# First graph layer of a four-layer GNN kernel: gather matmuls by pairs with alternating row halves, own share made ahead of the gather, degrees turned back by two-column matmuls, late weights in three loads, last tile weighed on VectorE

**Profiler page.** How to read it: one execution, slowest core, us unless ns; L and a number is a source line. 1 busy time by engine, 2 the same in 40 slices (tenths; PEclk the granted TensorE clock), 3 DMA queues, 4 the chain that set the end, 5 groups by cost and what they waited for, 6 DMA issues and landing times.

```text
span 224.9 us, 6599 instructions; the slowest of 8 cores (223.2 to 224.9 us)
## 1 busy us (share of the span) xinstructions
PE 207.0 (92%) x2397; PEld 148.8 (66%) x2397; DVE 165.8 (74%) x421; ACT 118.0 (52%) x321; POOL 32.6 (14%) x65
## 2 busy tenths in 40 slices
PE   7899999999889999999899998998899987999891
PEld 7675566776776766666598886777655534678560
DVE  2685986889577988768895777889775778757561
ACT  2542280445259546026454789999866556674300
POOL 6150447497204000000000000000000000000000
PEclk9999999999999999999999999999999999999999
DMA  5835647000000992000000000000049700000001
GB/s 151 247 115 207 204 128 243 3 0 3 0 1 3 181 146 50 0 3 3 3 6 0 3 0 3 6 0 3 0 162 277 310 3 3 0 0 3 0 6 54
DMA packets 2341, 14.22 MB, mean 63 GB/s; under 512 B 256, under 2 KB 512, under 8 KB 1024
## 3 DMA queue, kind: packets, MB, share of 16 engines
q1 hardware_dynamic: 2160, 11.64, 16.1%
q0 software_dynamic: 144, 2.10, 5.6%
HBM read 15.57 MB, written 0.26 MB: 70 GB/s over the span
## 4 chain that ended last, share of the span: by engine, by line
PE 62%; DMA 12%; DVE 11%; issue 6%; ACT 5%; SPq 1%; DVEq 0%; ACTq 0%
DMA adjT<-adj_t 12%; PE ps L1117 10%; PE ps L1432 5%; PE ps L1795 4%; PE ps L1843 4%; PE ps L676 4%; PE ps L1893 3%; PE ps L1459 3%; PE ps L1333 3%; PE ps L1832 3%; ACT adjM L1574 2%; DVE picks L2022 2%; PE ps L290 2%; PE ps L1823 2%; PE ps L1476 2%
## 5 line engine op out<-in xcount | busy, mean ns | idle before, releaser
L1574 ACT ACTIVATE adjM<-ps,nmax 128x128 f32<-128x128 f32 x64 | 22.7, 381 | 2.1 <-DVE nmax L1659 2.1
L1117 PE MATMUL ps<-adjT,hn 128*64 128x256 f32 x192 | 21.8, 382 | 0.0
L1117 PEld LDWEIGHTS ps<-adjT,hn 128*64 128x64 f32 x192 | 13.3, 137 | 7.4 <-issue 1.0
L179 PE MATMUL ps<-ones 128*128 128x128 f32 x86 | 14.5, 317 | 1.5 <-POOL ones L469 1.5
L179 PEld LDWEIGHTS ps<-ones 128*128 128x128 f32 x86 | 12.8, 226 | 3.0 <-issue 2.9
L1574 ACT ACTIVATION_READ_ACCUMULATOR adjM<-ps,nmax 128x1 f32 x64 | 14.2, 223 | 0.0
L1476 PE MATMUL ps<-ident,adjM 128*128 128x128 f32 x64 | 9.8, 278 | 3.6 <-DVE adjM L1667 3.6
L506 POOL TENSOR_TENSOR dd<-dd,beta 128x640 f32<-128x640 f32 x8 | 10.9, 1371 | 14.6 <-DVE dd L924 14.6
L1343 ACT ACTIVATE picks<-ps,w_s 128x512 f32<-128x512 f32 x16 | 10.2, 685 | 5.3 <-PE ps L1333 5.3
L1351 DVE SCALAR_TENSOR_TENSOR picks<-picks 128x512 f32<-128x512 f32 x16 | 10.4, 688 | 3.4 <-PE ps L1795 3.4
L1659 DVE TENSOR_REDUCE nmax<-ps 128x4 f32<-128x512 f32 x16 | 10.9, 686 | 2.3 <-PE ps L1465 2.3
(11 more groups left out here) (337 smaller groups left out, 481.0 us busy)
## 6 DMA issues: line engine op xcount, KB each, us to landing
adjT<-adj_t SPq DMA_DIRECT2D x8, 1024.0 KB, 8.4
adj<-adj_n POOLq DMA_DIRECT2D x1, 2048.0 KB, 17.2
w_s<-w SPq DMA_DIRECT2D x1, 1701.0 KB, 9.6
w_s<-w SPq DMA_DIRECT2D x1, 448.5 KB, 8.0
w_s<-w SPq DMA_DIRECT2D x1, 260.0 KB, 4.1
xs<-x SPq DMA_DIRECT2D x1, 256.0 KB, 3.1
w_s<-w SPq DMA_DIRECT2D x1, 256.0 KB, 4.5
out<-adj SPq DMA_DIRECT2D x2, 128.0 KB, 2.4
```

The costliest lines, as they stand in the source:

```text
L179: nc.tensor.matmul(bank[b][:, 0:P], ones[:, :], ones[:, :], start=True, stop=True)
L1117: mm = nc.tensor.matmul(hid_in[a][half(par), :], hn[:, q, :], adjT[:, q, at:at + HALF // 2], start=False, stop=q == T - 1, skip_group_chec ...
L1574: nc.scalar.activation(Pb[:, s % 2, par, i, :], bank[2 * (s % 2) + par][:, i * COLS:(i + 1) * COLS], ACT.Exp, bias=top_g[:, s, par, i:i + ...
```

**Old kernel.**

| | before |
|---|---|
| time, median of 3 runs | 226.24 us (225.87 to 227.31) |
| time of the profiled execution | 226.44 us, span 224.9 us on the slowest core |
| busy, share of the span: PE | 207.0 us, 92% |
| PEld | 148.8 us, 66% |
| DVE | 165.8 us, 74% |
| ACT | 118.0 us, 52% |
| POOL | 32.6 us, 14% |
| mean granted clock of the 8 cores | 0.995 to 1.0 |

**Computes.**

```python
h = x @ W
s = leaky_relu(h @ a_node, 0.2)
alpha = softmax(where(H.T > 0, s, NEG))                  # hyperedge over its nodes
agg = einsum('ben,bnf->bef', alpha, h)
beta = sigmoid((h @ a_gn)[:, None, :] + (agg @ a_ge)[:, :, None])
all_he = elu(beta[..., None] * h[:, None, :, :] + (1.0 - beta[..., None]) * agg[:, :, None, :])
deg = maximum(adj.sum(-1), 1.0)[:, None]
industry = einsum('nm,bmf->bnf', adj / deg, x @ W_ind)
coefs1 = softmax(where(H > 0, attn_scores(elu(agg)), NEG))   # node over its hyperedges
g = einsum('bne,benf->bnf', coefs1, all_he)
pair = stack([industry, g], axis=2)
out = einsum('bnk,bnkf->bnf', softmax(attn_scores(pair)), pair)
```

**Patch.**

- `gathered` now fills both tiles of a pair, and its matmuls alternate between the upper and the lower row half; it waits for `taken` of both tiles of the pair before.
- GpSimd's `own_share` multiplies the node's own row by beta, which needs no gather; VectorE's `taken` multiplies the gathered rows by 1 - beta out of PSUM into `zz`, and `shifted` adds the two from SBUF. `diff` and `blend` are gone; rings are 4 deep, not 3.
- The degrees, 4 partial rows of them, are added and turned by 8 matmuls with two columns of the identity each, in place of 4 transposes and an addition.
- `w1` comes in three loads, one after another, and `b2_rep` is made by ScalarE.
- VectorE weighs tile 7. Three `unread` products are left out, and several steps stand in another order on TensorE, VectorE and ScalarE.

```diff
@@ -50,6 +50,8 @@
                wh_t=HEADS * P, wh=HEADS * HID, w_out=HEADS * F, bh=HEADS)
+W1_FIRST = 5 * P + 2 + 3 * F
+W1_TURNED = W1_FIRST + HEADS * P
...
@@ -458,8 +461,12 @@
                     eng.wait_ge(adj_in[i], 16)
-                eng.dma_start(w1_s[:, :], w1).then_inc(w1_in, 16)
-                for s in (x_in, w0a_in, h_in, w0_in, w1_in):
+                eng.dma_start(w1_s[:, 0:W1_FIRST], w1[:, 0:W1_FIRST]).then_inc(w1_in, 16)
+                eng.wait_ge(w1_in, 16)
+                eng.dma_start(w["wh_t"], w1[:, W1_FIRST:W1_TURNED]).then_inc(wh_t_in, 16)
+                eng.wait_ge(wh_t_in, 16)
+                eng.dma_start(w1_s[:, W1_TURNED:], w1[:, W1_TURNED:]).then_inc(wh_in, 16)
+                for s in (x_in, w0a_in, h_in, w0_in, wh_in):
                     eng.wait_ge(s, 16)
@@ -501,11 +508,12 @@
                 eng.wait_ge(k_["beta"], 1)
-                def blend(t):
-                    eng.wait_ge(k_["diff"], t + 1)
-                    nc.gpsimd.tensor_tensor(dd[:, t % RING, :, :], dd[:, t % RING, :, :],
+                def own_share(t):
+                    if t >= RING:
+                        eng.wait_ge(k_["z"], t - RING + 1)
+                    nc.gpsimd.tensor_tensor(own[:, t % RING, :, :], hW[:, t, 0:F].unsqueeze(1).to_broadcast([P, SLOTS, F]),
                                             beta[:, t, :].unsqueeze(2).to_broadcast([P, SLOTS, F]), ALU.mult)\
-                        .then_inc(k_["blended"], 1)
+                        .then_inc(k_["own_share"], 1)
...
@@ -513,15 +521,14 @@
                         .then_inc(k_["weighed"], 1)
-                for t in range(4):
-                    blend(t)
+                eng.wait_ge(k_["proj_s"], 6)
+                for t in range(T - 1):
+                    own_share(t)
                 weigh(0)
                 weigh(1)
-                for t in range(4, T):
-                    blend(t)
-                    weigh(t - 2)
-                weigh(T - 2)
-                weigh(T - 1)
+                own_share(T - 1)
+                for t in range(2, T - 1):
+                    weigh(t)
             FIRST_CONST, CONSTS = 5, 7 + 2 + 1 + SLOTS + 3
@@ -609,15 +616,16 @@
-                def gathered(t):
-                    tt, par = divmod(t, 2)
-                    if t >= 2:
-                        eng.wait_ge(k_["z"], t - 1)
+                def gathered(tt):
+
+                    if tt >= 1:
+                        eng.wait_ge(k_["taken"], 2 * tt)
                     for k in range(SLOTS):
-                        dst = bank[2 * par + k // 5][:, k % 5 * F:(k % 5 + 1) * F]
                         for j in range(3):
-                            mm = nc.tensor.matmul(dst, sel[half(par), k, columns_of(tt)], G[half(par), j, 0:F],
-                                                  start=j == 0, stop=j == 2)
+                            for par in range(2):
+                                dst = bank[2 * par + k // 5][:, k % 5 * F:(k % 5 + 1) * F]
+                                mm = nc.tensor.matmul(dst, sel[half(par), k, columns_of(tt)], G[half(par), j, 0:F],
+                                                      start=j == 0, stop=j == 2)
                     mm.then_inc(k_["gathered"], 1)
@@ -627,13 +635,12 @@
                 neighbours(1)
-                gathered(0)
                 eng.wait_ge(k_["heT_v"], 1)
...
                 eng.wait_ge(k_["small_gv"], 2)
+                gathered(0)
                 eng.wait_ge(k_["flags"], 1)
-                gathered(1)
                 need = more_flag(eng)
@@ -641,22 +648,24 @@
                 neighbours(2)
-                gathered(2)
+                gathered(1)
                 degrees(2)
...
                 slot_scores(1).then_inc(k_["small_s"], 1)
+                neighbours(3)
+                degrees(3)
+                neighbours(4)
+                eng.wait_ge(k_["deg_out"], 1)
+                for tt in range(TT):
+                    for a in range(CHUNK):
+                        mm = nc.tensor.matmul(bank[5][:, 2 * tt:2 * tt + 2], deg4[:, columns_of(tt)],
+                                              ident[:, 2 * a * 32:2 * (a + 1) * 32:32], start=a == 0, stop=a == CHUNK - 1)
+                mm.then_inc(k_["deg_t"], 1)
+                gathered(2)
+                neighbours(5)
+                if_more(eng, need, more_tensor)
                 gathered(3)
-                degrees(3)
-                neighbours(3)
-                gathered(4)
-                eng.wait_ge(k_["deg_out"], 1)
-                transpose_back(bank[5], deg4).then_inc(k_["deg_t"], 1)
-                neighbours(4)
-                neighbours(5)
-                unread(3, 6)
-                if_more(eng, need, more_tensor)
-                gathered(5)
-                eng.wait_ge(k_["deg_n"], 1)
+                eng.wait_ge(k_["deg_n"], 2)
                 for j in range(T):
@@ -668,7 +677,9 @@
                         eng.wait_ge(k_["gT"], tt - 1)
-                    eng.wait_ge(k_["weighed"], 2 * tt + 2)
+                    eng.wait_ge(k_["weighed"], min(2 * tt + 2, T - 1))
+                    if tt == TT - 1:
+                        eng.wait_ge(k_["last_weighed"], 1)
                     b = bank[(6, 5)[tt % 2]]
@@ -679,12 +690,10 @@
                 summed(0)
-                gathered(6)
                 eng.wait_ge(k_["ind_out"], 1)
...
                                      start=True, stop=True).then_inc(k_["ind_pre"], 1)
-                gathered(7)
                 eng.wait_ge(k_["rdeg_s"], 1)
@@ -728,7 +737,8 @@
                 eng.wait_ge(w1_in, 16)
-                eng.wait_ge(k_["z"], T)
+                eng.wait_ge(wh_t_in, 16)
+                eng.wait_ge(k_["taken"], T)
                 squared(range(0, 2))
@@ -792,11 +802,12 @@
                 slot_exp(2)
+                slot_exp(3)
                 if_more(eng, need, more_scalar)
...
                 nc.scalar.activation(rdegT[:, :], bank[5], ACT.Copy).then_inc(k_["rdeg_s"], 1)
-                slot_exp(3)
                 slot_exp(4)
+                slot_exp(5)
...
@@ -819,11 +830,12 @@
                         .then_inc(k_["ind_tanh"], 1)
-                slot_exp(5)
+                eng.wait_ge(w1_in, 16)
+                nc.scalar.activation(b2_rep[:, :], ones[:, :], ACT.Copy, scale=w["b2"]).then_inc(k_["b2"], 1)
+                slot_exp(6)
                 group_out(1)
+                slot_exp(7)
                 group_tanh(0)
-                slot_exp(6)
-                slot_exp(7)
                 share(0)
@@ -917,20 +929,18 @@
-                def diff(t):
-                    eng.wait_ge(k_["gathered"], t + 1)
-                    if t >= RING:
-                        eng.wait_ge(k_["z"], t - RING + 1)
-                    nc.vector.tensor_tensor(
-                        by_bank(dd, t % RING), hW[:, t, 0:F].unsqueeze(1).unsqueeze(1).to_broadcast([P, 2, 5, F]),
-                        slots_of(t), ALU.subtract).then_inc(k_["diff"], 1)
-
-                def shifted(t):
-                    eng.wait_ge(k_["blended"], t + 1)
+                def taken(t):
+                    eng.wait_ge(k_["gathered"], t // 2 + 1)
                     if t >= RING:
                         eng.wait_ge(k_["elu"], t - RING + 1)
-                    nc.vector.scalar_tensor_tensor(by_bank(zz, t % RING), by_bank(dd, t % RING), 1.0, slots_of(t),
-                                                   ALU.add, ALU.add).then_inc(k_["z"], 1)
+                    share = rest[:, t, :].rearrange("p (b k) -> p b k", b=2).unsqueeze(3).to_broadcast([P, 2, 5, F])
+                    nc.vector.tensor_tensor(by_bank(zz, t % RING), slots_of(t), share, ALU.mult).then_inc(k_["taken"], 1)
+
+                def shifted(t):
+                    eng.wait_ge(k_["own_share"], t + 1)
+                    eng.wait_ge(k_["taken"], t + 1)
+                    nc.vector.scalar_tensor_tensor(zz[:, t % RING, :, :], zz[:, t % RING, :, :], 1.0,
+                                                   own[:, t % RING, :, :], ALU.add, ALU.add).then_inc(k_["z"], 1)
...
@@ -941,9 +951,13 @@
                 nc.vector.reciprocal(beta[:, :, :], beta[:, :, :]).then_inc(k_["beta"], 1)
-                diff(0)
+                eng.wait_ge(k_["beta"], 1)
+                nc.vector.tensor_scalar(rest[:, :, :], beta[:, :, :], -1.0, 1.0, ALU.mult, ALU.add)\
+                    .then_inc(k_["rest"], 1)
+                eng.wait_ge(k_["rest"], 1)
+                taken(0)
                 need = more_flag(eng)
-                diff(1)
+                taken(1)
                 eng.wait_ge(k_["none_n"], 1)
@@ -963,22 +977,26 @@
                 shifted(1)
-                diff(2)
+                taken(2)
+                taken(3)
                 linear(0)
...
                         .then_inc(k_["small_sv"], 1)
-                shifted(2)
+                linear(1)
                 eng.wait_ge(k_["scored"], 2)
...
```

(52 more changed lines are left out.)

**After the run.** The edit cost 1.2% of the run time.

The changed kernel takes 229.55 us, median of its runs, where the kernel before takes 226.24 us; the ratio is 1.0117, with a 95% interval of 1.0076 to 1.0157. It is slower. The profiled execution took 228.91 us. The median span of the eight cores went from 223.9 to 226.3 us, so this is not one core alone.

The account below looks back on a forecast made before the run. TensorE was taken to bound the kernel, almost without a gap from the last adjacency chunk at 30.5 us to the first layer's end. Sum: 226.2 - 1.9 = 224.3 us, with a range of 222.6 to 226.3 us.

Parts of the forecast that it names:

- The gather in pairs takes 1.1 us for 60 matmuls: TensorE's gathers: alternating row halves give about 18 ns a matmul, 60 in 1.1 us, so each pair saves 1.0 us.
- What TensorE sheds before the first group sum (the first call of `summed`) is all spent: TensorE after the last adjacency chunk: near 2.9 us shed, all lost waiting for "taken" and the degree reciprocal.
- two single gathers are gone, and the sums come 1.9 us closer together: TensorE between first and second sums: two gathers of 1.0 us each go, so the second ends some 1.9 us earlier.
- GpSimd ends earlier: GpSimd at the last group sum: one weighing moves to VectorE, so that sum, started at 57.2 us before, follows.
- The stretched z operation as the way to a slower kernel: VectorE: every early z stretches beside GpSimd, pair gather stays near 33 ns a matmul, TensorE waits three microseconds more; 227.2 us.

**Why the prediction was wrong.**

The forecast was 224.3 us, 1.9 us faster; measured were 229.55 us, slower by 1.2% and outside of the range of 222.6 to 226.3 us. **The main cause of the measured outcome is that VectorE's z operation, the addition that completes a tile (`shifted`), now has both large inputs in SBUF, and VectorE's operations of this kind and the GpSimd multiplications hold each other up.** With GpSimd's fifteen operations on these tiles replaced by constant fills that read nothing, and all else as in the changed kernel, the time fell to 224.12 us and the z operation from 1.34 us (the mean on six of eight cores; 1.45 us on the slowest) to 0.82 us. That difference is an upper bound: the fills are also half as long as the multiplications, and they free the elu operation (`linear`) of what held it before the change too. The new arithmetic alone, put into the kernel before, already gave 229.75 us, with a ratio of 1.0117 (1.0022 to 1.0212); there the z operation took only 1.0 us, but GpSimd's shares of the own row took 1.84 us each, and on the slowest core TensorE's third group sum waited 1.90 us for the weighing behind them.

- **The gather in pairs takes 1.1 us for 60 matmuls.** Right: 1.07 us, 18 ns each, where one row half alone gave 35 ns. The third pair took 1.71 us, with the clock at 0.69.
- **What TensorE sheds before the first group sum (the first call of `summed`) is all spent, so that this sum starts near 40.9 us as before.** This is the step that failed. It starts at 45.35 us on the slowest core, 43.70 on the fastest, 44.47 on the median. The forecast had no term for VectorE's operations getting longer, and none for the flag (`more`) that VectorE sets behind two elu operations and a z operation and that TensorE waits for. In truth eight z operations took 11.5 us and not 6.5, and eight elu operations 10.1 us and not 8.1 (slowest cores); two of each between 39.75 and 46.9 us took 7.2 us, and the flag stands behind three of the four. TensorE waited 2.5 us for it. The other 1.1 us on the median core came up before that wait.
- **After that, two single gathers are gone, and the sums come 1.9 us closer together.** Right as a mechanism, and hidden. With GpSimd's reads taken away, the first sum started at 42.06 us and the second at 46.34, 4.28 us apart, where they were 6.56 us apart before: 2.3 us less. In the changed kernel it is 5.88 us, since the first sum ran at the lower clock (20 passes in 4.10 us instead of 2.50) after TensorE's wait.
- **GpSimd ends earlier.** Hardly: its last weighing ended at 56.35 us on the slowest core, where it was 56.57 us before (0.8 us earlier on the median core), though one weighing fewer is its own. Its own shares took 12.3 us, and the multiplications they replace 10.9; its weighings took 1.65 us each and not 1.40.
- **The stretched z operation as the way to a slower kernel.** The mechanism was named and its size was not: 227.2 us were given for it, tied to a slow pair gather that didn't come about. One row had it, an elu operation at 1.87 us beside GpSimd, where 0.81 is its time alone. Priced at half of the 1.06 that this row shows, for eight z operations, it is an estimated 4 us of VectorE's time (the runs gave 5.0 us), on an engine that was busy for 37.7 of the 48 us from 18 to 66 us.
- **The degree matmuls were not priced.** Sixteen passes, each with a weight load of 128 columns, took 1.96 us where four transposes took 0.66. With the transposes back the kernel took 228.53 us, and TensorE still came to its wait for the flag at 41.9 us on the median core, as in the changed kernel, so it is no main cause.

Two other explanations were tried. The clock fell to 0.60 between 46 and 50 us, after TensorE's wait: with filler products in the gaps it stayed at 1.0, and the kernel took 228.01 us, still 0.4% slower than before. With the degrees turned by transposes again, three cores kept the full clock through the same wait for the flag, and their fourth group sum still started at 59.23 to 59.48 us, where the median core had it at 56.80 us before the change. An earlier fall of the clock, to 0.57 to 0.69 between 34 and 38 us, came on four cores of the changed kernel and on three of the kernel with the fills, which was fast all the same. With the flag set earlier, TensorE started the first sum at 41.99 us and then waited 3.60 us for the next result of VectorE; 229.64 us. And the pair gather without the new arithmetic took 232.36 us, as each pair then waits until its PSUM banks have passed through three operations on two engines. So the two halves of the change belong together, as far as these placements show: the one releases PSUM early, and pays for it with an operation that GpSimd holds up. How much of the loss is the z operation's, how much the elu operation's and how much GpSimd's own lengthening was not separated.

The Trainium skill says in "SBUF — State Buffer", section "Who interferes with whom", that a VectorE instruction with two SBUF inputs contends with a GpSimd instruction that reads SBUF, and not with one that only writes. The Trainium skill, "SBUF — State Buffer", "Summary: rules for kernel authors", adds that the one of the two that is issued second is blocked until the first has finished. The runs agree with the first: 1.34 us beside GpSimd's multiplications, 0.82 us beside its fills, and 0.82 us wherever one of the large inputs is in PSUM.

**What to carry to other kernels.**

When a rewrite moves an input of a VectorE operation from PSUM to SBUF, look at what GpSimd does at that time, and price every such operation by the stretched rows of the profile before, not by its mean alone; then price GpSimd's side too. An operation "made ahead" on GpSimd isn't free if the engine that it runs beside is nearly full: here it removed a dependence and added a conflict. And when TensorE sheds work, ask which engine releases its next step, since a gap there can be paid twice, as a wait and as a slower clock behind it (4.10 us for a sum of 2.50 us on the slowest core here, though little of it reached the last sum).

**What the runs showed of the hardware.**

- A VectorE operation of 128 x 640 fp32 with two SBUF inputs took 0.81 us alone and up to 1.87 us beside a GpSimd multiplication; two in a row took 3.52 to 3.68 us. GpSimd's own multiplication went from 1.26 to 1.84 us around 43 us: both sides lose.
- A constant fill by GpSimd of the same size (0.64 us) left VectorE at 0.82 us.
- Tiny operations are held too. The maximum of the degrees with 1, 128 x 8 from SBUF to SBUF, took 0.45 us before and 1.04 us with the transposes put back, where a GpSimd multiplication had started at 37.32 us; reading PSUM in the changed kernel it took 0.16 us, beside a GpSimd that happened to be idle, so which of the two spared it isn't shown:

```profile
37.56 1.04 DVE L1032 TENSOR_SCALAR rdeg<-deg 128x8 f32<-128x8 f32 x1
```

```profile
39.32 0.16 DVE L1031 TENSOR_SCALAR rdeg<-ps 128x8 f32<-128x8 f32 x1
```

- Matmuls that alternate between the two row halves ran at 18 ns each with 64 moving columns, against 35 ns on one half. Sixteen fp32 passes with only two moving columns cost 0.12 us each, with a weight load of 128 columns before each of them, where the four transposes with 128 moving columns cost 0.165 us each: the narrow moving side saved little per pass and needed four times as many. At clock 1.0 throughout, in the kernel with fillers, the sixteen took 1.84 to 1.92 us.
- After one and the same TensorE wait of 2.49 us, in one execution, the granted clock differed from core to core: between 46 and 50 us it was 1.0 on three cores and 0.76 to 0.79 on four, with the transposes put back.
